# A quantised feed-forward stage with its table difference on VectorE, its bias inside the product, and an fp32 down product

## The reference, cut to the stage that changes

The kernel computes two transformer layers over 2,048 tokens of 128 features: cross attention, a mixture of experts, a second cross attention, and a feed-forward block that works in fixed point. Only this last block changes.

## Time and profile before

| | before |
|---|---|
| median of three runs | 382.32 us |
| lowest and highest | 381.93, 386.69 us |
| profiled execution, its span | 381.8 us |
| TensorE busy | 313.7 us (82%) |
| VectorE busy | 305.4 us (80%) |
| ScalarE busy | 239.2 us (63%) |
| GpSimd busy | 154.5 us (40%) |
| GpSimd table difference, 128x1024, 8 times | 21.6 us, 2703 ns each |
| chain that ended last, over the whole span | TensorE 53%, VectorE 21%, issue 16%, ScalarE 5% |

### The profile page before, as it was taken

How to read it: one execution, slowest core, us unless ns; L and a number is a source line. 1 busy time by engine, 2 the same in 40 slices (tenths; PEclk the granted TensorE clock), 3 DMA queues, 4 the chain that set the end, 5 groups by cost and what they waited for, 6 DMA issues and landing times.

```text
span 381.8 us, 10062 instructions
## 1 busy us (share of the span) xinstructions
PE 313.7 (82%) x3259; PEld 282.6 (74%) x3259; DVE 305.4 (80%) x803; ACT 239.2 (63%) x557; POOL 154.5 (40%) x253
## 2 busy tenths in 40 slices
PE   5878587787877799999999999999986775657655
PEld 4877465565556699999999999999975665557654
DVE  3788779999976886878787879784827778998985
ACT  3577486676662676767676767673553486767663
POOL 3556647878861410010101100102334769975430
PEclk9699979999996899999999999999999987898989
DMA  7315000000000000000000000000000000000001
GB/s 258 128 42 203 1 3 2 4 1 0 0 3 0 2 1 2 1 2 3 0 1 0 0 0 3 0 3 0 3 2 1 0 0 3 0 14 16 27 15 41
DMA packets 3345, 7.46 MB, mean 20 GB/s; under 512 B 368, under 2 KB 2416, under 8 KB 3184
## 3 DMA queue, kind: packets, MB, share of 16 engines
q1 hardware_dynamic: 3312, 7.06, 5.6%
HBM read 6.01 MB, written 1.05 MB: 18 GB/s over the span
## 4 chain that ended last, share of the span: by engine, by line
PE 53%; DVE 21%; issue 16%; ACT 5%; POOL 3%; DMA 1%; DVEq 1%; POOLq 0%; SPq 0%; ACTq 0%
PE ps L451 20%; PE ps L465 6%; PE ps L476 4%; PE ps L478 3%; PE ps L477 3%; DVE arena_f L1057 3%; PE ps L271 2%; PE ps L588 2%; DVE arena_r L1317 2%; DVE arena_f L1295 2%; PE ps L273 2%; PE ps L272 2%; DVE rowmax L1047 2%; DVE arena_f L1311 1%; DVE arena_f L1301 1%
## 5 line engine op out<-in xcount | busy, mean ns | idle before, releaser
L815 ACT ACTIVATE arena_f<-ps 128x176 f32<-128x176 f32 x160 | 50.8, 319 | 47.1 <-PE ps L451 44.9
L1375 POOL COPY mean<-meanvar 128x2 f32<-128x2 f32 (+1 forms) x32 | 7.9, 247 | 152.7 <-DVE meanvar L990 140.7
L1152 DVE SCALAR_TENSOR_TENSOR arena_f<-arena_f,wexp,ps 128x176 f32<-128x176 f32 x160 | 59.3, 392 | 9.5 <-ACT arena_f L815 6.0
L451 PE MATMUL ps<-gu_hi,xT_hi 128*128 128x352 f32 x160 | 58.5, 365 | 3.7 <-DVE arena_f L1152 3.7
L451 PE MATMUL ps<-gu_hi,xT_lo 128*128 128x352 f32 x160 | 53.4, 334 | 0.0
L451 PE MATMUL ps<-gu_lo,xT_hi 128*128 128x352 f32 x160 | 53.1, 332 | 0.0
L1160 DVE TENSOR_TENSOR arena_r<-ps,arena_r 128x512 fp32r<-128x512 f32 x64 | 39.6, 622 | 8.0 <-ACT arena_r L821 5.9
L271 PE MATMUL ps<-xT_hi,w_hi 128*128 128x256 f32 (+1 forms) x56 | 19.6, 350 | 26.2 <-DVE xT_lo L1001 14.6
L821 ACT CAST arena_r<-ps 128x512 fp32r<-128x512 f32 x64 | 33.9, 535 | 7.2 <-PE ps L465 3.7
L465 PE MATMUL ps<-const,arena_f 128*128 128x128 f32 x224 | 35.2, 276 | 0.0
L451 PEld LDWEIGHTS ps<-gu_hi,xT_hi 128*128 128x128 f32 x160 | 31.5, 197 | 4.5 <-DVE arena_f L1152 4.2
(11 more groups left out here) (150 smaller groups left out, 933.9 us busy)
## 6 DMA issues: line engine op xcount, KB each, us to landing
arena_f<-in_gu SPq DMA_DIRECT2D x1, 1760.0 KB, 7.5
arena_f<-in_ctx SPq DMA_DIRECT2D x8, 128.0 KB, 2.5
out<-x SPq DMA_DIRECT2D x8, 128.0 KB, 1.9
arena_f<-in_down SPq DMA_DIRECT2D x1, 896.0 KB, 5.6
x<-in_x SPq DMA_DIRECT2D x1, 768.0 KB, 6.1
arena_f<-in_w SPq DMA_DIRECT2D x1, 517.0 KB, 6.9
arena_f<-in_w SPq DMA_DIRECT2D x1, 384.0 KB, 3.3
const<-in_const SPq DMA_DIRECT2D x1, 261.5 KB, 4.9
```

The lines of the kernel that those rows point to most:

```text
L451: mm = pe.matmul(ps[:, bank_of(i, u), 0:UW], a[:, s, i * P:(i + 1) * P], b[:, u * UW:(u + 1) * UW], start=(k == 0), stop=(k == 2))
L815: act.activation(silu[:, b], ps[:, b, 0:INTER], ACT.Silu).then_inc(S["silu_done"], 1)
L1152: dve.scalar_tensor_tensor(out=hid[:, i, u * INTER:(u + 1) * INTER], in0=silu[:, bank_of(i, u)], scalar=wexp[:, s, i, u:u + 1], in1=ps[:, ...
```

```diff
+def ff_items():
+    whole = [(2 * g, 2) for g in range(NPAIR - 1)]
+    return whole + [(NT - 2, 1), (NT - 1, 1)]
+ITEMS = ff_items()
...
-        n_, base_, frac_, g0_, g1_, y_, oq_ = carve(arena_f[:, 7808:], [2 * 1024] * 6 + [2 * PW])
-        (n_i, base_i, frac_i) = (a.bitcast(I32).rearrange("p (s n) -> p s n", s=2) for a in (n_, base_, frac_))
-        g_lo = g0_.rearrange("p (s n) -> p s n", s=2)
-        g_hi = g1_.rearrange("p (s n) -> p s n", s=2)
+        wff = sb("wff", [P, F_COLS])
+        bias_raw = sb("bias_raw", [BIAS_ROWS, B_COLS])
+        bias_r = sb("bias_r", [BIAS_ROWS, B_COLS], F32R)
+        ones_r = sb("ones_r", [BIAS_ROWS, PW], F32R)
+        n_, base_, low_, rise_, y_, yq_, oq_ = carve(arena_f[:, 7808:], [2 * 1024] * 6 + [2 * PW])
+        n_i = n_.bitcast(I32).rearrange("p (s n) -> p s n", s=2)
+        base_i = base_.bitcast(I32).rearrange("p (s n) -> p s n", s=2)
+        low = low_.rearrange("p (s n) -> p s n", s=2)
+        rise = rise_.rearrange("p (s n) -> p s n", s=2)
         y_i = y_.bitcast(I32).rearrange("p (s n) -> p s n", s=2)
-        oq = oq_.rearrange("p (s n) -> p s n", s=2)
+        yq = yq_.rearrange("p (s n) -> p s n", s=2)
         oq_i = oq_.bitcast(I32).rearrange("p (s n) -> p s n", s=2)
-        yq_hi_, yq_lo_ = carve(arena_r, [2 * 1024] * 2)
-        yq_hi = yq_hi_.rearrange("p (s c n) -> p s c n", s=2, c=FC)
-        yq_lo = yq_lo_.rearrange("p (s c n) -> p s c n", s=2, c=FC)
-        b_q = sb("b_q", [P, FC + 1])
         quarter = sb("quarter", [P, 1])
...
+            sp.dma_start(wff[:], wff_d).then_inc(S["wff_in"], 16)
+            for k, (t, nt) in enumerate(ITEMS):
+                sp.wait_ge(S["x4_ready"], k + 1)
+                sp.dma_start(out_d[:, t:t + nt, :], x[:, t:t + nt, :]).then_inc(S["out_done"], 16)
+            sp.wait_ge(S["out_done"], 16 * NITEM)
...
+            def ff_turn(k):
+                t, nt = ITEMS[k]
+                pe.wait_ge(S["fxn_ready"], t // 2 + 1)
+                if k >= 1:
+                    pe.wait_ge(S["fxT_hi"], k)
+                    pe.wait_ge(S["fxT_lo"], k)
+                for i in range(nt):
+                    mm = pe.transpose(ps[:, 7, i * P:(i + 1) * P], xn[:, t // 2 % 2, t % 2 + i, :], ident)
                 mm.then_inc(S["fxT_done"], 1)
...
+            def ff_up(k):
+                n = ITEMS[k][1] * P
+                pe.wait_ge(S["fxT_hi"], k + 1)
+                pe.wait_ge(S["fxT_lo"], k + 1)
+                if k >= 2:
+                    pe.wait_ge(S["n_ready"], k - 1)
                 for c in range(FC):
...
+                    at = (k % 2) * 1024 + c * n
+                    o = ps_[:, at:at + n]
+                    pe.matmul(o, bias_r[:, B_UP + c * P:B_UP + (c + 1) * P], ones_r[:, 0:n], start=True, stop=False)
+                    mm = split3(pe, o, W_UP + c * P, xT_hi[:, k % 2, 0:n], xT_lo[:, k % 2, 0:n], first=False)
+                mm.then_inc(S["up_done"], 1)
+            def ff_down(k):
+                nt = ITEMS[k][1]
+                n = nt * P
+                pe.wait_ge(S["yq_ready"], k + 1)
+                if k >= 2:
+                    pe.wait_ge(S["oq_ready"], k - 1)
+                for i in range(nt):
+                    o = ps[:, 4 + k % 2, i * P:(i + 1) * P]
+                    pe.matmul(o, ones_r[:, 0:P], bias_r[:, B_DOWN:B_DOWN + P], start=True, stop=False)
+                    for c in range(FC):
+                        mm = pe.matmul(o, yq[:, k % 2, c * n + i * P:c * n + (i + 1) * P],
+                                       wff[:, F_DOWN + c * P:F_DOWN + (c + 1) * P], start=False, stop=(c == FC - 1))
                 mm.then_inc(S["fd_done"], 1)
...
             pe.wait_ge(S["axT_lo"], NPAIR)
             pe.wait_ge(S["aq_kept"], NPAIR)
-            ff_turn(0, 0)
+            pe.wait_ge(S["bias_ready"], 2)
+            pe.wait_ge(S["ones_set"], 1)
+            pe.wait_ge(S["wff_in"], 16)
+            ff_turn(0)
             scores1(NPAIR - 1, 1)
             p1_turn(NPAIR - 2, 0)
-            ff_up(0, 0)
+            keep_warm(4, 1)
+            ff_up(0)
             values1(NPAIR - 2, 0)
+            ff_turn(1)
             p1_turn(NPAIR - 1, 1)
-            ff_turn(1, 1)
             pe.wait_ge(S["adiff"], NPAIR)
-            ff_up(1, 1)
+            ff_up(1)
             values1(NPAIR - 1, 1)
-            steps(pe, 0, 2, NPAIR - 2, NPAIR + 2, feed)
+            ff_turn(2)
+            pe.wait_ge(S["x3_ready"], NT)
+            pe.wait_ge(S["apT_kept"], NPAIR)
+            for k in range(NITEM + 1):
+                if k + 2 < NITEM:
+                    ff_up(k + 2)
+                if k + 3 < NITEM:
+                    ff_turn(k + 3)
+                if k >= 1:
+                    ff_down(k - 1)
...
+            act.wait_ge(S["bias_in"], 16)
+            act.copy(bias_r[:, B_UP:B_UP + FF], bias_raw[:, B_UP:B_UP + FF])
+            act.activation(bias_r[:, B_DOWN:B_COLS], bias_raw[:, B_DOWN:B_COLS], ACT.Copy,
+                           scale=QUANT).then_inc(S["bias_hi"], 1)
...
+            def ff_high(k):
+                n = ITEMS[k][1] * P
+                act.wait_ge(S["fxT_done"], k + 1)
+                if k >= 2:
+                    act.wait_ge(S["up_done"], k - 1)
+                act.copy(xT_hi[:, k % 2, 0:n], ps[:, 7, 0:n]).then_inc(S["fxT_hi"], 1)
+            def ff_n(k):
+                n = ITEMS[k][1] * P
+                act.wait_ge(S["up_done"], k + 1)
+                if k >= 2:
+                    act.wait_ge(S["rise_ready"], k - 1)
+                at = (k % 2) * 1024
+                act.activation(n_i[:, k % 2, 0:FC * n], ps_[:, at:at + FC * n], ACT.Identity,
+                               scale=QUANT).then_inc(S["n_ready"], 1)
+            def ff_gelu(k):
+                m = ITEMS[k][1] * P * FC
+                s = k % 2
+                act.wait_ge(S["base_ready"], k + 1)
+                if k >= 2:
+                    act.wait_ge(S["y_ready"], k - 1)
+                act.activation(low[:, s, 0:m], base_i[:, s, 0:m], ACT.Gelu, scale=1 / QUANT).then_inc(S["glo_done"], 1)
+                act.activation(rise[:, s, 0:m], base_i[:, s, 0:m], ACT.Gelu, scale=1 / QUANT,
                                bias=quarter[:]).then_inc(S["ghi_done"], 1)
...
+            def ff_yq(k):
+                m = ITEMS[k][1] * P * FC
+                act.wait_ge(S["y_ready"], k + 1)
+                if k >= 2:
+                    act.wait_ge(S["fd_done"], k - 1)
+                act.copy(yq[:, k % 2, 0:m], y_i[:, k % 2, 0:m]).then_inc(S["yq_ready"], 1)
+            def ff_oq(k):
+                n = ITEMS[k][1] * P
+                act.wait_ge(S["fd_done"], k + 1)
+                if k >= 2:
+                    act.wait_ge(S["x4_ready"], k - 1)
+                act.copy(oq_i[:, k % 2, 0:n], ps[:, 4 + k % 2, 0:n]).then_inc(S["oq_ready"], 1)
+            ff_high(0)
             keep_p1T(NPAIR - 2, 0)
             exps1(NPAIR - 1, 1)
-            ff_n(0, 0)
+            ff_n(0)
+            ff_high(1)
             keep_p1T(NPAIR - 1, 1)
-            ff_high(1, 1)
-            ff_gelu(0, 0)
-            ff_n(1, 1)
-            steps(act, 0, 2, NPAIR - 2, NPAIR + 2, feed)
+            ff_gelu(0)
+            ff_n(1)
+            ff_high(2)
+            for k in range(NITEM + 2):
+                if 1 <= k <= NITEM:
+                    ff_yq(k - 1)
+                if 1 <= k and k + 1 < NITEM:
+                    ff_n(k + 1)
+                if k + 3 < NITEM:
+                    ff_high(k + 3)
+                if k >= 2:
+                    ff_oq(k - 2)
+                if k + 1 < NITEM:
+                    ff_gelu(k + 1)
...
+            dve.wait_ge(S["bias_hi"], 1)
+            lo = slice(BIAS_LO, BIAS_ROWS)
+            dve.tensor_tensor(bias_r[lo, B_UP:B_UP + FF], bias_raw[lo, B_UP:B_UP + FF],
+                              bias_r[lo, B_UP:B_UP + FF].bitcast(F32), ALU.subtract).then_inc(S["bias_ready"], 1)
+            dve.scalar_tensor_tensor(out=bias_r[lo, B_DOWN:B_COLS], in0=bias_raw[lo, B_DOWN:B_COLS], scalar=QUANT,
+                                     in1=bias_r[lo, B_DOWN:B_COLS].bitcast(F32), op0=ALU.mult,
+                                     op1=ALU.subtract).then_inc(S["bias_ready"], 1)
...
+            def ff_low(k):
+                n = ITEMS[k][1] * P
+                dve.wait_ge(S["fxT_hi"], k + 1)
+                if k >= 2:
+                    dve.wait_ge(S["up_done"], k - 1)
+                low_part(xT_lo[:, k % 2, 0:n], ps[:, 7, 0:n], xT_hi[:, k % 2, 0:n], "fxT_lo")
+            def ff_knots(k):
+                m = ITEMS[k][1] * P * FC
+                s = k % 2
+                dve.wait_ge(S["n_ready"], k + 1)
+                if k >= 2:
+                    dve.wait_ge(S["ghi_done"], k - 1)
+                dve.tensor_scalar(base_i[:, s, 0:m], n_i[:, s, 0:m], -KNOT, None,
+                                  ALU.bitwise_and).then_inc(S["base_ready"], 1)
+                dve.wait_ge(S["base_ready"], k + 1)
```

(217 more changed lines are left out.)

## The result

The changed kernel takes 389.06 us, against 384.24 us before in the runs beside it: 1.0137 of the time before (95% interval 1.0083 to 1.0192; the quotient of the two medians is 1.0125). It is slower by 1.4%, clear of noise but less than 2%. Its profiled execution spans 387.2 us, that of the kernel before 381.8 us.

A forecast was written before the change was run, and what follows sets the result against it. VectorE was taken to bound the feed-forward stage; 10 us from seven strides and about 2.5 us at the end, less about 0.5 us for bias preparation, gave 382.3 - 12 = 370.3 us, range 362 to 379 us.

The forecast's parts named there:

- the one that set TensorE aside: Feed-forward stage: TensorE setting the stride was the strongest way to the other side, 389 us, but was given little chance.
- The price: TensorE in the feed-forward stage: 26 products a pair at about 0.30 us, 7.8 us, more if fp32 products pass twice.
- The clock: TensorE's granted clock in the feed-forward stage: expected to rise as TensorE's busy share came near one.
- VectorE as the bound, slowed by GpSimd's difference: Feed-forward stage before the change: VectorE busy 9.67 of 10 us, stride 7.4 us, slowed beside a 2.7 us GpSimd difference.
- The contention that was to go: VectorE's forming of the interpolated integers: 2.79 and 3.21 us beside GpSimd's difference, 1.21 us in the last full pair.
- The sum: Whole kernel: seven strides gain 1.4 us each, 10 us; the end gains about 2.5 us; bias preparation costs about 0.5 us.
- The fillers: Feed-forward stage: without filler products the clock might stay low, and TensorE would then set a stride of 8.4 us.
- The rival time of 389 us: Feed-forward stage: with a low clock TensorE sets a stride of 8.4 us, 1.0 us longer than before; given little chance.

## Why the prediction was wrong

The main cause: the bias was added by products with 64 contraction rows, set one by one among products with 128. TensorE loses about 0.2 us at full clock, and 0.3 us at half, at each change between the two ((0.86 - 0.48) / 2 and (1.45 - 0.85) / 2 for one of the four chunks of the up product, which has two changes). A pair has twelve changes, so 2.4 to 3.6 us. With nothing altered but the bias array, padded with zeros to 128 rows, and the ones it is multiplied with, lengthened to match, the kernel took 371.2 us instead of 389.1, and with the 64 rows kept but the changes halved it took 372.5 us. The Trainium skill, page "TensorEngine Tiling (Array Packing)", section "Key Properties", says that changing the tiling mode drains TensorE; the steps of 0.2 and 0.3 us agree with it, if 64 rows beside 128 count as such a change, which no run here shows by itself.

The step that failed is the one that set TensorE aside. The prediction priced TensorE at 26 products of 0.30 us, 7.8 us a pair, and more if an fp32 product passes twice. That was already above its own new stride (the distance from one pair to the next) of 6.0 us. It gave the case "little" all the same, because a TensorE busy all the time was expected to get its clock back. Three things were wrong with it:

- The price. 0.30 us is the mean length of a record, and records of pipelined products overlap: plain ones of 256 columns start 0.12 us apart at full clock and 0.21 us at half. By these distances, and with the fp32 products' two passes in it (128 records for 64 products), the same round with 128-row bias products takes about 4.1 us at full clock (333.21 to about 337.3 in that kernel), well under VectorE's 5.6 us.
- The missing term. The row changes were not in the sum. With them one round of TensorE in the changed kernel, from one pair's transpose to the next, took 6.4 us at full clock (351.09 to 357.46) and 11.0 us at half (332.40 to 343.43). So TensorE was the slower of the two at either clock.
- The clock. It did not rise with the load: it stayed at 0.50 from 324 to 346 us, with TensorE busy 10 of 10 us from 328 us on, and again from 364 to 380 us. With eight filler products put back into each step the first low stretch was 14 us, and the kernel took 386.3 us. With 128 rows the low stretches were about 4 us each, but without any bias product, and with the changes halved, the first one lasted some 14 and 16 us, so the row changes alone do not explain the low clock. The Trainium skill, page "TensorE: Matmul & The Clock Gate", section "What's actually happening", has the clock follow how busy TensorE has been; a busy share of 10 of 10 us at half clock for 18 us does not agree with that. What decided the clock here stays open.

The other steps:

- VectorE as the bound, slowed by GpSimd's difference. Right for the kernel before. Once TensorE no longer stood in the way (128 rows), VectorE was busy 9.72 of 10 us and its stride fell from 7.4 to 5.6 us; 6.0 us had been forecast.
- The contention that was to go. Partly right. The longest VectorE pass did fall from 2.8 to 3.2 us to 1.22 us, and in the kernel before even a mask of 0.68 us took 2.85 us beside the GpSimd pass. But with the 128 rows kept and the difference back on GpSimd the pass that forms the integers also took 1.22 us, and the kernel 387.4 us, because VectorE waited about 2.65 us a step for GpSimd and the two hardly overlapped. How much of the old stride was contention was not tried by itself; what is shown is that the move is worth 16 us in the new order.
- The sum: 10 us from the strides, 2.5 us at the end, 0.5 us lost to bias preparation. The 128-row kernel, at 371.2 us, looks like the 370 us forecast, but in part by luck. In its profiled execution the strides gave 13.5 us against the kernel before (six of them took 34.4 us, not 47.9) and the end 2.7 us, while the first pass that forms the integers came 5.8 us later. The changed kernel had the late start too (5.2 us), gained only 3.5 us in the strides and lost 3.7 us at the end, where TensorE was at half clock. Why the stage starts later was not tried; without any bias product the first pass was still 2.8 us late.
- The fillers. Removing them alone from the kernel before cost 0.5% (384.9 us), as long as VectorE set the stage.
- The rival time of 389 us is the measured one, by luck. It was made of a stride of 8.4 us, 1.0 us longer than before; the measured six strides average 7.4 us (8.0 before), with rounds of TensorE between 6.4 and 11.0 us, and the loss lies at the start and the end.

## What to carry to other kernels

Keep the contraction rows of neighbouring products equal: bias products zero-padded to 128 rows cost 1.2 us against none at all, which is within the noise, and the same products with 64 rows cost 18 us more. When work is moved off the engine that bounds a stage, price the next engine from the distances between starts of its instructions, at both levels of the clock, and compare that sum with the new stride; where the sum is above the stride, do not set it aside on the hope of a better clock. A full engine is not proof of full speed: look at the granted clock beside it.

## What was not expected of the hardware

- A change between 64-row and 128-row products costs about 0.2 us at the full granted clock and 0.3 us at half, in each direction. Two 64-row products side by side cost as much over 128-row ones as a single one does: 0.45 against 0.38 us at full clock, about 0.6 us for either at half.
- TensorE shown as busy for 10 of 10 us was held at half clock for some 18 us on end.
- An fp32 product of 128x128 by 128 leaves two records, about 0.11 us apart at full clock in the 128-row kernel (eight records in 0.86 us).
- In the kernel before, a VectorE mask that takes 0.68 us elsewhere took 2.85 us beside a GpSimd difference of 2.81 us, while a VectorE pass that began 0.23 us before another such difference kept its 1.21 us and the difference took 3.21 us.
